# Another order of work in each attention slot of a decoder layer

### What is the reference?

```python
def attention(x):                       # x: (32, 128, 128), 16 heads of 64
    xn = layernorm(x)
    q, k, v = xn @ wq.T + bq, xn @ wk.T + bk, xn @ wv.T + bv
    q, k = rope(q, k)
    scores = einsum("bhqd,bhkd->bhqk", q, k)
    scores = where(causal, -inf, scores)
    attn = softmax(scores / sqrt(64))
    return (attn @ v) @ wo.T + bo

x = x + attention(x)
x = x + correlation_attention(layernorm(x), ctx)
x = x + experts(layernorm(x))
```

### What does the change do?

In each slot TensorE now takes the scores right behind the values, the output projection behind the scores, and the turn of the coming sequence behind that (slot 0 keeps its turn ahead of the scores). The first query projection comes ahead of the first turned probabilities, and each of the next two moves ahead by one place, so that three of four stand ahead of the weighting. ScalarE takes the fourth group of exponentials of the step before ahead of the copy of the values. VectorE takes the residual of the output projection and the split of the turned tokens between the first and the second search for maxima. A constant that shifts the address at which a slot's TensorE instructions begin goes from 186 to 168. No computation is added or left out.

```diff
@@ -55,7 +55,7 @@
 SW = EARLY_AT + PAIRS * HT
 BLOCKS = SW // HT
 FETCH = 256
-SPLIT_AT = 186
+SPLIT_AT = 168
 
 
 def early(n):
@@ -577,10 +577,10 @@
                                          bank(EVEN + r).rearrange("p (c m f) -> p c m f", c=2, m=2), ACT.Copy).then_inc(heads_ready, 1)
 
             def slot(t):
+                if 0 <= t - 1 < STEPS:
+                    exponentials(t - 1, 3)
                 if 0 < t < STEPS:
                     copy_v(t)
-                if 0 <= t - 1 < STEPS:
-                    exponentials(t - 1, 3)
                 if t == 1 - AHEAD:
                     act.wait_ge(var_ready, 2)
                     nc.scalar.activation(tmp_v[:, XB:], tmp_v[:, XB:], ACT.Sqrt).then_inc(std_ready, 1)
@@ -895,14 +895,17 @@
                 if 0 < t and t + 1 < STEPS:
                     rotate(t + 1, 1, 0)
                     rotate(t + 1, 1, 1)
-                if 0 <= t - OP_LAG < B:
-                    add_heads(t - OP_LAG)
-                if 0 <= t and t + XN_AHEAD < B:
+                if t == 0:
                     split_xnT(t + XN_AHEAD)
                 if 0 <= t - 1 < STEPS:
                     invert_sums(t - 1, 2)
                 if 0 <= t < STEPS:
                     find_max(t, 0)
+                if 0 <= t - OP_LAG < B:
+                    add_heads(t - OP_LAG)
+                if 0 < t and t + XN_AHEAD < B:
+                    split_xnT(t + XN_AHEAD)
+                if 0 <= t < STEPS:
                     find_max(t, 1)
                 if t + AHEAD < STEPS:
                     rotate(t + AHEAD, 0, 0)
@@ -1323,30 +1326,31 @@
                     pe.addr_align(FETCH, offset=FETCH - SPLIT_AT)
                 if 0 < t < STEPS:
                     project_v(t)
-                if 0 <= t - OP_LAG < B:
-                    project_heads(t - OP_LAG)
-                if 0 <= t and t + XN_AHEAD < B:
-                    if t == 0:
-                        pe.wait_ge(xnT_ready, XN_AHEAD)
-                    else:
-                        pe.wait_ge(v_ready, 2 * t + 2)
+                if t == 0:
+                    pe.wait_ge(xnT_ready, XN_AHEAD)
                     turn(t + XN_AHEAD)
                 if 0 <= t < STEPS:
                     score(t)
+                if 0 <= t - OP_LAG < B:
+                    project_heads(t - OP_LAG)
+                if 0 < t and t + XN_AHEAD < B:
+                    pe.wait_ge(v_ready, 2 * t + 2)
+                    turn(t + XN_AHEAD)
+                if s < STEPS:
+                    project_qk(s, 0, 0)
                 if 0 <= before < STEPS:
                     turn_probs(before, 0)
                     turn_probs(before, 1)
                 if s < STEPS:
-                    project_qk(s, 0, 0)
+                    project_qk(s, 0, 1)
                 if 0 <= before < STEPS:
                     turn_probs(before, 2)
                     turn_probs(before, 3)
                 if s < STEPS:
-                    project_qk(s, 0, 1)
+                    project_qk(s, 1, 0)
                 if 0 <= before < STEPS:
                     weigh(before)
                 if s < STEPS:
-                    project_qk(s, 1, 0)
                     project_qk(s, 1, 1)
                 if t == 1 - AHEAD:
                     turn(t + XN_AHEAD)
```

### What does the profiler show before the change?

The page is one execution under the profiler, slowest core; times in us unless marked ns, Lnnn a source line. Parts: engine busy times, 40 slices in busy tenths (PEclk is TensorE's granted clock), DMA queues, the critical chain, the costliest instruction groups (busy, mean ns, idle before and its releaser), DMA issues.

```text
span 791.7 us, 25980 instructions
## 1 busy us (share of the span) xinstructions
PE 658.6 (83%) x9669; PEld 561.5 (71%) x9669; DVE 550.5 (70%) x1662; ACT 442.8 (56%) x1662; POOL 423.1 (53%) x385
## 2 busy tenths in 40 slices
PE   2557879999999999999997779946986799699980
PEld 1346768888888888888886657724765699599760
DVE  6855678888888888888874359997744466378422
ACT  3136677787788778777877455524541244244420
POOL 2344666777668677776763041150077770365374
PEclk9767999999999999999999989987869799899995
DMA  9950000000000000000000700000011354255322
GB/s 281 260 179 2 2 4 4 2 3 4 3 3 4 4 3 3 4 3 3 3 3 3 213 1 0 0 1 1 1 51 51 120 164 117 81 154 147 113 81 60
DMA packets 58612, 42.26 MB, mean 53 GB/s; under 512 B 5882, under 2 KB 53762, under 8 KB 58500
## 3 DMA queue, kind: packets, MB, share of 16 engines
q1 hardware_dynamic: 53952, 31.17, 13.7%
q0 software_dynamic: 4096, 8.40, 3.6%
q10 hardware_dynamic: 452, 1.13, 0.4%
HBM read 22.59 MB, written 18.09 MB: 51 GB/s over the span
## 4 chain that ended last, share of the span: by engine, by line
PE 63%; DVE 14%; issue 8%; POOL 8%; ACT 4%; DMA 2%; DVEq 0%; POOLq 0%; ACTq 0%
PE banks L1247 8%; PE banks L1290 6%; PE banks L1558 5%; PE banks L1262 5%; PE banks L1204 5%; PE banks L1305 4%; POOL x_rows L485 4%; PE banks L1205 4%; PE banks L1206 4%; POOL arena_c L502 4%; PE banks L1270 3%; PE banks L1542 3%; PE banks L1313 2%; PE banks L1553 2%; PE banks L1231 2%
## 5 line engine op out<-in xcount | busy, mean ns | idle before, releaser
L558 ACT ACTIVATE arena_b<-banks,negmax 128x128 f32<-128x128 f32 (+1 forms) x512 | 168.9, 368 | 3.1 <-DVE negmax L863 3.1
L419 POOL TENSOR_TENSOR arena_a<-arena_a 128x1024 f32<-128x1024 f32 x64 | 153.0, 2391 | 31.2 <-DVE arena_a L847 31.2
L425 POOL TENSOR_TENSOR arena_b<-arena_b,rsums 128x384 f32<-128x384 f32 x128 | 103.6, 830 | 108.5 <-DVE rsums L873 108.5
L847 DVE TENSOR_TENSOR arena_a<-banks,tabs 128x1024 f32<-128x1024 f32 x128 | 150.5, 1215 | 3.8 <-PE banks L1206 3.4
L558 ACT ACTIVATION_READ_ACCUMULATOR arena_b<-banks,negmax 128x1 f32 x512 | 120.6, 236 | 0.0
L568 ACT ACTIVATE arena_b<-banks 128x384 f32<-128x384 f32 x128 | 56.6, 501 | 75.6 <-PE banks L1290 75.4
L502 POOL DMA_INDIRECT arena_c<-y_rows,dest x64 | 60.8, 949 | 67.5 <-DMA y_rows<-arena_a 41.6
L485 POOL DMA_INDIRECT x_rows<-arena_c,dest x64 | 62.2, 972 | 57.0 <-DVE dest L1090 37.8
L710 ACT ACTIVATE arena_a<-banks 128x256 f32<-128x256 f32 x90 | 34.6, 385 | 85.5 <-PE banks L1558 65.9
L858 DVE TENSOR_TENSOR banks<-banks,mask_h 128x256 f32<-128x256 f32 x128 | 53.9, 421 | 28.2 <-PE banks L1270 28.2
L1204 PE MATMUL banks<-xnT_hi,wqk 128*128 128x512 f32 x128 | 61.0, 477 | 11.9 <-DVE arena_a L847 7.8
(11 more groups left out here) (209 smaller groups left out, 1619.3 us busy)
## 6 DMA issues: line engine op xcount, KB each, us to landing
x_rows<-zeros SPq DMA_DIRECT2D x2, 2880.0 KB, 14.7
arena_a<-x_rows SPq DMA_DIRECT2D x30, 192.0 KB
y_rows<-arena_a SPq DMA_DIRECT2D x30, 192.0 KB
xs<-in_x SPq DMA_DIRECT2D x4, 512.0 KB, 10.8
arena_b<-in_w SPq DMA_DIRECT2D x1, 2048.0 KB, 8.3
out_x<-xs SPq DMA_DIRECT2D x8, 256.0 KB, 2.4
x_rows<-arena_c,dest POOLq DMA_INDIRECT x64, 2.2
arena_c<-y_rows,dest POOLq DMA_INDIRECT x64, 2.5
```

Of the source, the lines that this page charges most:

```text
L419: nc.gpsimd.tensor_tensor(qkT[:, s % 2, a], parts[:, m % 2, 0], parts[:, m % 2, 1], ALU.add).then_inc(rope_done, 1)
L425: nc.gpsimd.tensor_tensor(blocks, blocks, rsums[:, t % 2, a].unsqueeze(2).broadcast_to([P, BLOCKS, HT]), ALU.mult)\
L558: last = nc.scalar.activation(probs[:, t % 2, a, stretch(n)], bank(S_BANK + a)[:, stretch(n)], ACT.Exp, bias=negmax[:, a, n:n + 1], accum_ ...
L847: nc.vector.tensor_tensor(parts[:, m % 2].rearrange("p u h (n t) -> p (u h) n t", t=2 * T)[:, two], raw.unsqueeze(1).broadcast_to([P, 2, G ...
```

### How long did it take before?

| | before |
|---|---|
| median of three runs | 793.43 us (791.13 to 794.5) |
| the profiled execution | 793.45 us, span 791.7 us |
| TensorE matmuls busy | 658.6 us, 83% of the span |
| TensorE weight loads busy | 561.5 us, 71% |
| VectorE busy | 550.5 us, 70% |
| ScalarE busy | 442.8 us, 56% |
| GpSimd busy | 423.1 us, 53% |
| busy between 260 and 300 us (attention): TensorE, VectorE, ScalarE, GpSimd | 39.80, 34.03, 31.59, 29.47 us |

### Faster or slower?

The kernel now needs 7.6% more time.

The kernel after takes 851.97 us (851.84 to 853.43), the kernel before 792.28 us beside it (790.87 to 794.5): 1.0761 of the time before, 95% interval 1.0728 to 1.0794, so 59.7 us slower. The profiled execution took 851.9 us, with a span of 850.0 us where it was 791.7 us.

The account below looks back on a forecast made before the run. It took TensorE and an equally long loop through ScalarE as bounds: 2.8 - 1.2 = 1.6 us more per step, 25 x 1.6 = 40 us, with the ends 793.4 + 41 = 834 us; predicted 835 us, 812 to 852 us.

Parts of the forecast that it names:

- Two equal bounds before: Steady attention steps: TensorE busy 39.80 of 40 us, and a second loop through ScalarE just as long; step 11.59 us.
- the loop over ScalarE: Attention: scores wait for the fourth exponentials of the step before; loop grows about 1.6 us, to some 13.2 us.
- the sum given for it: Loop in the kernel before: 2.6 us from 293.59 to 296.19 us, and the other 9.0 us ScalarE's own.
- Which way: Whole kernel: slower 0.88, same 0.05, faster 0.07; strongest other side, scores' wait is slack, not a loop: about 786 us.
- where TensorE would wait: In front of the scores: TensorE, no longer having enough to do, waits there for ScalarE.
- 2.02 us of output projection: Between scores and first turned probabilities: the moved output projection adds 2.02 us to the loop.
- 0.1 us of turn: Ahead of the first turned probabilities: one more turn adds about 0.1 us to the loop.
- 0.70 us of projection: Ahead of the first turned probabilities: a query projection, 296.48 to 297.18 us, adds 0.70 us to the loop.
- 1.2 us for the copy of the values: ScalarE: the copy leaves the loop, 1.31 us by its row, saving about 1.2 us with the overlap.
- ScalarE's own 9.0 us: From first turned probabilities to the end of the next fourth exponentials: ScalarE works without a gap, 9.0 us before.
- the wait for the rotation: Weighting waits behind a projection whose bank VectorE must first have rotated: more loss possible, no size given.
- The ends of attention: First four steps, without output projection, gain about 0.3 us each; the last two lose about 0.9 us each.

### Why the prediction had the cause but not the size

The main cause of the loss is that the output projection, and with it the residual and the split that follow it on VectorE, went into a loop between TensorE and ScalarE that was already as long as the slot. The scores need the banks that ScalarE's fourth exponentials free, and those exponentials stand, in ScalarE's order, behind the copies of the turned probabilities, which TensorE makes behind the scores. With the output projection alone moved behind the scores the kernel took 864.42 us instead of 792 us, and its slots 14.02 us instead of 11.60 us.

- **Two equal bounds before.** The prediction said that TensorE, busy 39.80 of 40 us, and the loop over ScalarE were equally long. That held, but the sum given for it, 2.6 us from the end of the fourth exponentials to the first turned probabilities and 9.0 us of ScalarE's own work from there to the end of the next fourth exponentials, doesn't show it: between two equal points of a steady pace any such sum gives the slot. Only the starts right behind the exponentials and ScalarE's lack of gaps spoke for it. A run showed it. With most of the output projection's matmuls made small, TensorE had 0.5 us less to do in a slot, and the slot went from 11.60 to 11.53 us only; 0.33 us of wait for the exponentials appeared in front of the scores. TensorE's work could therefore give no gain, and anything put into the loop was lost in full.
- **Which way.** Slower was right, and so was where TensorE would wait: 1.45 us in front of the scores, for the exponentials.
- **The size.** The forecast was 835 us, 41 us more than before, from 1.6 us per slot: 2.02 us of output projection, 0.1 us of turn and 0.70 us of projection, less 1.2 us for the copy of the values. Measured were 59.7 us. The 851.97 us lie at the very edge of the range of 812 to 852 us, and as a ratio, 1.0761, they lie just above it, as 852 / 793.4 = 1.074. The growth was 2.28 us in three slots of four and 2.82 us in the fourth. What stands ahead of the first turned probabilities was sized about right: these came 5.02 us behind the start of the scores instead of 2.40 us, 2.62 us more where 2.8 us were forecast. The step that failed is ScalarE's own 9.0 us, which the prediction took to run on "without a gap" and to shrink by the 1.2 us of the copy of the values. From the first turned probabilities to the next scores, 9.19 us before, the kernel after took 8.86 us, only 0.33 us less. Two gaps that the sum had at nothing make the difference of 0.86 us. The copy of the second turned probabilities comes later by about 0.35 us, since these use the bank of the turned tokens and wait until VectorE has split them, behind the residual. The copy of the heads waits 0.51 us for the weighting, as this stands behind a projection whose bank VectorE has still to rotate. In every fourth slot the first query projection needs the tokens split in that very slot, and waits 1.18 us. There the two gaps are absent, and 0.54 us more than in the other slots remain.
- **The runs on those terms.** With the turn and the split ahead of the output projection and the residual, the slot was 13.43 us throughout and the kernel took 838.23 us instead of 851.97 us. With the projections back in their old places it took 832.52 us, with slots of 13.33 us. The prediction had named the wait for the rotation, as something that could add more, and had given it no price; the wait for the split it had not seen.
- **The projection's 0.70 us.** These were counted in full, but the first projection runs while the turned probabilities would have waited anyway. With the projections put back, the copy of the first turned probabilities starts 4.89 us behind the scores instead of 5.02 us. Of the 19.5 us that came back, some 15 us lie in slots 5 to 26, the wait ahead of the copy of the heads and the longer fourth slots. Some 6 us lie in the steps ahead of the first output projection, and what set these was not taken apart.
- **The copy of the values.** Taking it out of the loop did help, by about what was forecast. In the fourth slots of the kernel after, which have neither gap, 314.79 - 306.86 = 7.93 us pass from the first turned probabilities to the next scores, against 9.19 us before. From the kernel with the output projection alone moved to the one with the projections put back, this stretch goes from 9.13 to 8.45 us (and the slot from 14.02 to 13.33 us), with some 0.5 us of new wait for the split in it. No run tried the copy alone.
- **The ends of attention.** The steps ahead of the first output projection gained 1.6 us in all, where about 1.2 us were forecast; 0.9 us of it came ahead of slot 1 and only 0.7 us in slots 1 to 4, so the nearness is in part luck. Slots 27 to 30, which have no turn, lost 1.8, 1.8, 1.8 and 0.3 us, 5.7 us in all; the forecast had 1.6 us for each of the first three and 0.9 us for the fourth, and so the same sum from other terms.

### What carries over to other kernels?

An engine that is busy 99% of a stage can hide a loop through other engines that is just as long. Before moving work "to fill the engine", follow the shared buffer of the next step back around the in-order queues once, and add up what would then stand between its release and its next use. A piece of work brings its followers with it: here the waits for the split on VectorE cost 14 of the 60 us, and the forecast had no term for them. When work is left out of a program to measure it, keep the number of instructions, or look first for new issue waits in the trace.

### What did the runs show of the hardware that was not expected?

Leaving instructions out can cost time. With seven of eight matmuls of each output projection left out of the order before, the kernel took 833.87 us instead of 790 us beside it, as 1.23 us of wait for "issue" stood ahead of the first matmul of each slot. With the same number of instructions but small ones the wait was absent, and the slot took 11.53 us instead of 12.98 us. The kernel before shows such waits by itself. Slots 2 to 5, each behind a slot without an output projection, begin with 1.41 to 1.72 us of wait for "issue" at the same matmul, and slot 31, behind a slot without query and key projections, with 2.6 us; slots 6 to 30 have none. The slot's place in the instruction stream, which the program aligns by a constant, is the likely cause, but that is argued: no run changed that constant alone. The profile of the kernel before shows the transfers of instructions as a queue of their own, 120 to 366 us (queue, kind: packets, MB, share of the DMA engines):

```profile
q8 instruction: 43, 0.70, 1.1%
```

That is 0.70 MB / 43 = 16 KB each, and 43 in 246 us are two in a slot of 11.6 us. The view doesn't say which engine they feed. The Trainium skill's page "Runtime: NRT & Kernel Launch", section "Instruction fetch mechanics", says that an engine's instructions are refilled in blocks of 16 KiB while it runs; by the size of these packets, the trace agrees. The same section calls the cost of crossing a block mostly hidden. In the kernel before no such cost shows at the start of the steady slots, and there the trace agrees. With the matmuls left out 1.23 us of wait for "issue" stood there; whether that is the cost of crossing a block no run here shows.

The granted clock can fall within a stage of equal slots, too. With the output projection alone moved, the rows show 1.00 of full clock (2.4 GHz) from 276.1 to 290.1 us, but 0.58 between 261.8 and 265.9 us, and there the sixteen matmuls of the output projection took 3.30 us instead of 2.05 us. From 262.5 to 265.0 us the windows view gives 0.50, the level of 1.2 GHz. Ahead of the fall TensorE had waited 0.69 us and 1.05 us and then run the scores, as it also did in the slots that kept the full clock. The kernel after, with one wait of 1.46 us in front of each group of scores, kept 1.00 from 120 to 366 us.
